# Attention's bulk transfers one an iteration from ScalarE's queue, and a bias product over 65 zero-padded rows

### Which function is being tuned?

```python
x = x + attention(ln_c(x))              # 8 heads of 32 along axis i: softmax(QK')V, sigmoid gate, Wo, bo
t = ln_t(x)                             # 16384 tokens of 128 channels
logits = t @ router_w.T                 # 8 experts; the two best, with weights that sum to 1
out = t
for e in range(8):
    h = gelu(t @ w1[e] + b1[e])
    y = h @ w2[e] + b2[e]
    out = out + combine[:, e:e + 1] * y
x = x + out
```

### Which lines change?

The blank records are written in 31 transfers of five chunks, one an iteration, where there were 16 of ten chunks, two an iteration; each waits for the one before, and the first scatter of each batch waits only for as many as it can reach. The loads of the w1 table leave SyncE's queue for ScalarE's: one side of one expert's records in each of iterations 8 to 21, where there were two in each of iterations 8 to 14. The loads of the w2 table go to ScalarE's queue as well: four in the last iteration and ten in the one behind it. `both` and `b2_pairs` get 65 partitions where they had 2: rows 2 to 64 of both are zero, and one more transfer fills those of the table from `blank`.

```diff
--- before.py
+++ after.py
@@ -110,7 +110,8 @@
         w1_pairs = sb("w1_pairs", [P, CLASSES * RECORD])
         b1_col = sb("b1_col", [P, EXPERTS])
         b2_split = sb("b2_split", [2, EXPERTS * P], F32R)
-        both = sb("both", [2, P], F32R)
+        BIAS_ROWS = 65
+        both = sb("both", [BIAS_ROWS, P], F32R)
         router_b1 = sb("router_b1", [2 * EXPERTS, P])
         router_t = sb("router_t", [P, EXPERTS])
 
@@ -187,7 +188,7 @@
 
 
         RING_IN, RING_OUT, RING_W, RING_Y, RING_T = 10, 4, 4, 4, 4
-        b2_pairs = sb("b2_pairs", [2, CLASSES * RECORD], F32R)
+        b2_pairs = sb("b2_pairs", [BIAS_ROWS, CLASSES * RECORD], F32R)
         rows_in = sb("rows_in", [P, RING_IN, ROW])
         sb("gap_to_qk_parts", [P, 150])
 
@@ -214,7 +215,7 @@
         t_bank, h_bank, y_bank = bank[:, 0:2, 0:P], bank[:, 2:4, 0:2 * P], bank[:, 4:8, 0:2 * P]
 
         wqkvg_in, small_in, wo_in, router_in = sem("wqkvg_in"), sem("small_in"), sem("wo_in"), sem("router_in")
-        b2_in, w1_in, w2_in, b2_pairs_in = sem("b2_in"), sem("w1_in"), sem("w2_in"), sem("b2_pairs_in")
+        b2_in, w1_in, w2_in, b2_pairs_in, b2_zeros_in = sem("b2_in"), sem("w1_in"), sem("w2_in"), sem("b2_pairs_in"), sem("b2_zeros_in")
         x_in = [sem("x_in_even"), sem("x_in_odd")]
         const_step, consts_ready = sem("const_step"), sem("consts_ready")
         minus_in = sem("minus_in")
@@ -244,7 +245,7 @@
         STACK_ROWS = 3 * HD + 1
         STACK_DMAS = 3 * QUAD
         EARLY_DMAS = 2
-        BLANK_AT_ONCE = 10
+        BLANK_AT_ONCE = 5
         BLANK_DMAS = -(-CHUNKS // BLANK_AT_ONCE)
         PAIRS_FROM_ITERATION = 8
         PAIR_DMAS = 2 * (EXPERTS - 1)
@@ -310,12 +311,6 @@
                 cut = slice(pair * TOK // 2, (pair + 1) * TOK // 2)
                 sp.wait_ge(ring_act, n)
                 sp.dma_start(stack[3 * HD:STACK_ROWS, g % 2, 0, :, cut], max_t[:, cut]).then_inc(max_in[pair], 16)
-
-            def load_pairs(table, matrices, a, loaded):
-                first, n = pairs_from(a)
-                records = table[:, first * RECORD:(first + n) * RECORD].rearrange("p (k r) -> p k r", r=RECORD)
-                sp.dma_start(records[:, :, 0:P], matrices[:, a:a + 1, :].broadcast_to([P, n, P])).then_inc(loaded, 16)
-                sp.dma_start(records[:, :, P:2 * P], matrices[:, a + 1:EXPERTS, :]).then_inc(loaded, 16)
 
             sp.wait_ge(x_in[0], 16)
             load(2)
@@ -344,25 +339,18 @@
                     place_maxima(g + 1, 0, act_read.of(g, "MT01"))
                 if g + 2 < GROUPS:
                     build_stacks(g + 2, EARLY_DMAS, STACK_DMAS)
-                if 0 <= g - PAIRS_FROM_ITERATION < EXPERTS - 1:
-                    load_pairs(w1_pairs, w1_map, g - PAIRS_FROM_ITERATION, w1_in)
-                if g == GROUPS - 2:
-                    sp.wait_ge(stack_in[0], stacked(GROUPS - 2))
-                    sp.wait_ge(stack_in[1], stacked(GROUPS - 1))
-                    for a in range(2):
-                        load_pairs(w2_pairs, w2_map, a, w2_in)
-                if g == GROUPS - 1:
-                    for a in range(2, EXPERTS - 1):
-                        load_pairs(w2_pairs, w2_map, a, w2_in)
 
             for g in range(GROUPS):
                 iteration(g)
 
             sp.wait_ge(b2_step, 4)
             sp.wait_ge(ring_dve, dve_read.of(GROUPS, "O"))
+            zeros = b2_pairs[2:BIAS_ROWS, :].bitcast(F32).rearrange("p (k r) -> p k r", r=RECORD // 2)
+            sp.dma_start(zeros, blank[2:BIAS_ROWS, 0:RECORD // 2].unsqueeze(1).broadcast_to([BIAS_ROWS - 2, 2 * CLASSES, RECORD // 2])
+                         ).then_inc(b2_zeros_in, 16)
             for a in range(EXPERTS - 1):
                 first, n = pairs_from(a)
-                records = b2_pairs[:, first * RECORD:(first + n) * RECORD].bitcast(F32).rearrange("p (k r) -> p k r", r=RECORD)
+                records = b2_pairs[0:2, first * RECORD:(first + n) * RECORD].bitcast(F32).rearrange("p (k r) -> p k r", r=RECORD)
                 split = b2_split[:, :].bitcast(F32).rearrange("p (e c) -> p e c", c=P)
                 sp.dma_start(records[:, :, 0:P], split[:, a:a + 1, :].broadcast_to([2, n, P])).then_inc(b2_pairs_in, 16)
                 sp.dma_start(records[:, :, P:2 * P], split[:, a + 1:EXPERTS, :]).then_inc(b2_pairs_in, 16)
@@ -398,7 +386,7 @@
                 pool.wait_ge(const_step, n + 2)
                 pool.sem_inc(consts_ready, 1)
                 nc.gpsimd.memset(ones16[:, :], 1.0).then_inc(const_step, 1)
-                nc.gpsimd.memset(both[:, :].bitcast(F32), 1.0).then_inc(const_step, 1)
+                nc.gpsimd.memset(both[:, :].bitcast(F32), 0.0).then_inc(const_step, 1)
                 nc.gpsimd.memset(keep[4][:, :], 1.0).then_inc(const_step, 1)
                 nc.gpsimd.memset(keep[2][:, :], 1.0).then_inc(const_step, 1)
                 nc.gpsimd.memset(chunk_end[:, 0:1], 0.0).then_inc(const_step, 1)
@@ -416,9 +404,10 @@
                 pool.wait_ge(const_step, n)
                 nc.gpsimd.affine_select(out=before16[:, :], in_=ones16[:, :], compare_op=ALU.is_gt, fill=0.0, base=0,
                                         pattern=[[1, P]], channel_multiplier=-1).then_inc(const_step, 1)
+                nc.gpsimd.memset(both[0:2, :].bitcast(F32), 1.0).then_inc(const_step, 1)
                 for k in (4, 2):
                     nc.gpsimd.memset(keep[k][:, :].rearrange("p (k c) -> p k c", c=k * COLS)[:, :, 0:1], 0.0).then_inc(const_step, 1)
-                n += EXPERTS + CLASSES + 2 + 3
+                n += EXPERTS + CLASSES + 2 + 4
                 pool.wait_ge(const_step, n)
                 pool.sem_inc(consts_ready, 1)
 
@@ -470,8 +459,9 @@
                 nc.gpsimd.tensor_tensor(tokens, tokens, wide(rstd[:, k, COLS:]), ALU.mult).then_inc(tn_ready, 1)
 
             def place_rows(m):
-                if m == 0:
-                    pool.wait_ge(blank_placed, 16 * BLANK_DMAS)
+                if m == BATCHES[batch_of(m)][0]:
+                    taken = (sum(BATCHES[batch_of(m)]) * COLS * P + CLASSES * (P - 1)) // P
+                    pool.wait_ge(blank_placed, 16 * -(-taken // BLANK_AT_ONCE))
                 pool.wait_ge(row_of_ready, batch_of(m) + 1)
                 pool.wait_ge(fields_sent, batch_of(m) + 1)
                 for c in range(COLS):
@@ -571,12 +561,21 @@
                 act.wait_ge(log_done, COLS * g + c + 1)
                 nc.scalar.activation(denom[:, c % 2], denom[:, c % 2], ACT.Exp, scale=-1.0).then_inc(gate_ready, 1)
 
-            def place_blanks(start):
-                act.wait_ge(consts_ready, 2)
-                for n in range(start, min(start + 2, BLANK_DMAS)):
-                    first, last = n * BLANK_AT_ONCE, min((n + 1) * BLANK_AT_ONCE, CHUNKS)
-                    act.dma_start(placed[first * P:last * P, :].rearrange("(t p) r -> p t r", p=P),
-                                  blank[:, :].unsqueeze(1).broadcast_to([P, last - first, ROW])).then_inc(blank_placed, 16)
+            def place_blanks(n):
+
+                if n == 0:
+                    act.wait_ge(consts_ready, 2)
+                else:
+                    act.wait_ge(blank_placed, 16 * n)
+                first, last = n * BLANK_AT_ONCE, min((n + 1) * BLANK_AT_ONCE, CHUNKS)
+                act.dma_start(placed[first * P:last * P, :].rearrange("(t p) r -> p t r", p=P),
+                              blank[:, :].unsqueeze(1).broadcast_to([P, last - first, ROW])).then_inc(blank_placed, 16)
+
+            def load_pairs(table, matrices, a, side, loaded):
+                first, n = pairs_from(a)
+                records = table[:, first * RECORD:(first + n) * RECORD].rearrange("p (k r) -> p k r", r=RECORD)
+                weights = matrices[:, a + 1:EXPERTS, :] if side else matrices[:, a:a + 1, :].broadcast_to([P, n, P])
+                act.dma_start(records[:, :, side * P:(side + 1) * P], weights).then_inc(loaded, 16)
 
             def first_share(b):
 
@@ -642,14 +641,26 @@
                     send_fields(batch_at(g, 5))
                 if here:
                     exponentials(g, 3)
+                if 0 <= g - PAIRS_FROM_ITERATION < PAIR_DMAS:
+                    load_pairs(w1_pairs, w1_map, *divmod(g - PAIRS_FROM_ITERATION, 2), w1_in)
+                if g == GROUPS - 1:
+                    act.wait_ge(stack_in[0], stacked(GROUPS - 2))
+                    act.wait_ge(stack_in[1], stacked(GROUPS - 1))
+                    for k in range(4):
+                        load_pairs(w2_pairs, w2_map, *divmod(k, 2), w2_in)
                 if next1:
                     project_v("V1", g + 1, count("V1"))
                     project_gate("G1", g + 1, count("G1"))
                     maxima("MT01", 0, count("MT01"))
                 if here:
                     gates(g, 2)
-                if 2 * g < BLANK_DMAS:
-                    place_blanks(2 * g)
+                if g < BLANK_DMAS:
+                    place_blanks(g)
+                if g == GROUPS:
```

(5 more changed lines are left out.)

### Where does the old version spend its time?

How to read it: one execution, slowest core, us unless ns; L and a number is a source line. 1 busy time by engine, 2 the same in 40 slices (tenths; PEclk the granted TensorE clock), 3 DMA queues, 4 the chain that set the end, 5 groups by cost and what they waited for, 6 DMA issues and landing times.

```text
span 1007.2 us, 25100 instructions
## 1 busy us (share of the span) xinstructions
PE 867.6 (86%) x8805; PEld 682.9 (68%) x8805; DVE 729.7 (72%) x1993; ACT 617.3 (61%) x1451; POOL 606.2 (60%) x696
## 2 busy tenths in 40 slices
PE   3788888889899989999999999897507999999996
PEld 2466666667677767777777777676405888888885
DVE  5666755767586888888888888977663677766674
ACT  2455555556476667766766666566215777777774
POOL 5433363333847558767776776586374666666665
PEclk9989888889798999999999999999657999999999
DMA  3555565655455544443453453345312333333320
GB/s 87 116 129 131 132 135 129 128 119 130 121 130 135 144 110 111 117 119 96 107 139 86 107 137 98 86 103 154 89 52 73 90 89 92 90 91 89 83 66 18
DMA packets 104490, 107.15 MB, mean 106 GB/s; under 512 B 15704, under 2 KB 71543, under 8 KB 104368
## 3 DMA queue, kind: packets, MB, share of 16 engines
q1 hardware_dynamic: 74512, 77.66, 32.2%
q0 software_dynamic: 9056, 17.14, 5.4%
q10 hardware_dynamic: 20800, 10.75, 5.3%
HBM read 27.15 MB, written 29.43 MB: 56 GB/s over the span
## 4 chain that ended last, share of the span: by engine, by line
PE 46%; DVE 17%; POOL 8%; SPq 8%; issue 7%; ACT 6%; DMA 6%; ACTq 1%; POOLq 0%
PE bank L1370 8%; SPq L305 7%; PE bank L1359 6%; DMA stack<-max_t 5%; PE bank L1366 4%; PE bank L1145 4%; PE bank L1138 4%; PE bank L1153 3%; POOL placed L479 3%; PE bank L1109 3%; PE bank L1201 3%; PE bank L1156 3%; POOL out_dram L514 2%; PE bank L1111 2%; PE bank L1110 2%
## 5 line engine op out<-in xcount | busy, mean ns | idle before, releaser
L787 DVE TENSOR_REDUCE row_max<-bank 128x8 bf16<-128x1024 f32 x128 | 156.1, 1219 | 80.7 <-PE bank L1138 80.6
L514 POOL DMA_INDIRECT out_dram<-result,rows_in x155 | 152.3, 983 | 90.7 <-issue 75.8
L444 POOL TENSOR_TENSOR rstd<-var_eps,pow_half 128x8 f32<-128x8 f32 (+1 forms) x36 | 55.0, 1528 | 251.1 <-DVE var_eps L758 230.0
L566 ACT ACTIVATE prob<-bank 128x1024 f32<-128x1024 f32 x128 | 131.1, 1024 | 100.9 <-PE bank L1145 100.5
L479 POOL DMA_INDIRECT placed<-payload,row_of x128 | 128.4, 1003 | 36.8 <-issue 36.5
L684 ACT ACTIVATE act_h<-bank,pair_w 128x128 f32<-128x128 f32 x310 | 96.8, 363 | 52.9 <-PE bank L1359 52.9
L539 ACT ACTIVATE qk_parts<-bank 128x512 bf16<-128x512 f32 x128 | 76.6, 598 | 85.7 <-PE bank L1111 83.0
L782 DVE TENSOR_TENSOR qk_parts<-bank,qk_parts 128x512 bf16<-128x512 f32 x128 | 87.6, 684 | 41.3 <-ACT qk_parts L539 33.8
L1145 PE MATMUL bank<-stack 97*128 97x128 bf16 x1024 | 84.2, 229 | 31.3 <-DMA stack<-max_t 31.2
L1370 PE MATMUL bank<-w_pairs,act_h 128*128 x620 | 110.8, 301 | 0.0
L1085 DVE SCALAR_TENSOR_TENSOR half_sum<-bank,rows_in,kept 128x128 f32<-128x128 f32 x155 | 54.3, 351 | 73.8 <-PE bank L1370 72.4
(11 more groups left out here) (154 smaller groups left out, 2032.5 us busy)
## 6 DMA issues: line engine op xcount, KB each, us to landing
stack<-qk_parts SPq DMA_DIRECT2D x384, 128.0 KB
rows_in<-placed SPq DMA_DIRECT2D x155, 66.5 KB, 1.9
placed<-blank ACTq DMA_DIRECT2D x15, 665.0 KB, 7.0
xres<-in_x_dram SPq DMA_DIRECT2D x32, 256.0 KB, 2.7
out_dram<-result,rows_in POOLq DMA_INDIRECT x155
placed<-payload,row_of POOLq DMA_INDIRECT x128, 3.0
w_pairs<-in_L_ffn_w_dram SPq DMA_DIRECT2D x4, 448.0 KB, 5.5
w_pairs<-in_L_ffn_w_dram SPq DMA_DIRECT2D x4, 384.0 KB, 5.4
```

The costliest lines, as they stand in the source:

```text
L514: nc.gpsimd.indirect_dma_start(out_rows, bass.IndirectOffsetOnAxis(ap=rows_in[:, t % RING_IN, NUMBER:ROW].bitcast(I32), axis=0), result[:, ...
L566: nc.scalar.activation(prob[:, c % 2], score_exp, ACT.Exp, scale=SCALE).then_inc(prob_ready, 1)
L787: nc.vector.tensor_reduce(row_max[:, c, :], score_max, AX_X, ALU.max).then_inc(max_done, 1)
```

### What were the times without the change?

| | us |
|---|---|
| median of 3 runs | 1011.54 (1009.37 to 1016.0) |
| profiled execution, its own time | 1008.96 |
| its span in the trace | 1007.2 |

### What happened to the run time?

The kernel now needs 6.1% less time.

The changed kernel takes 951.62 us in the median (947.41 to 953.53, 4 runs) beside 1012.84 us before (4 runs in this comparison): a ratio of 0.939, 95% interval 0.934 to 0.944. The profiled execution's span is 951.8 us, where it was 1007.2, 55.4 us less.

A forecast was written before the change was run, and what follows sets the result against it. TensorE was taken to bound the second stage, and GpSimd's scatter after the change. The sum was 1011.5 - 27 (bias product) - 20 (attention's transfers) + 3 (attention's end) = 967.5 us; predicted 967, range 938 to 998.

The forecast's parts named there:

- The bias product: Second stage: 65 partitions remove 0.39 us a chunk lost around the product; GpSimd then sets 1.28 us; 27 us gained.
- The bulk transfers of attention: First half of attention: smaller, rarer transfers take away about half of 43 us of TensorE's waits; 20 us net gained.
- the part that was to come back: Attention: bulk reaches iterations that had none, and 45 issues of about 0.7 us each stand ahead of t_hi on ScalarE.
- The end of attention: Attention's end: ten w2 issues ahead of the last token columns, on the path to the last scatters; 3 us lost.
- The way to the other side: Product costs the same over 65 rows, 45 ScalarE issues of 1.2 us delay t_hi: 1037 us; slower by over 1%: 0.05.

### Why was the prediction right in total, and which terms were off?

The prediction was 967 us, within 938 to 998, and 951.62 us came out, a gain of 61 us in the medians. The main cause is twofold. Attention ends 42.3 us earlier, since the blank records no longer go out in pairs of large transfers, behind which the issues on SyncE's queue and with them the small transfers that the scores wait for came late; and the second stage is 29.4 us shorter, because the bias product over 65 rows no longer holds up the run of weight loads. The stretch between them gives back 16.3 us. Of the three terms one was right and two were mis-sized with opposite signs, by 22.3 and by 13.3 us, so that the total came as near as it did is in part luck.

- **The bias product.** The prediction took 0.39 us a chunk as lost around a product over two partitions, for weight loads that cannot run ahead, a pace of GpSimd's scatter of 1.28 us as the new bound, and counted 27 us of a computed 33. With the padding alone the kernel took 973.88 us and the second stage 217.9 us instead of 246.7. TensorE's chunk, where nothing else held it, went from 1.51 to 1.12 us, as the sum of the slots said, though not slot by slot: the transpose's fell from 0.20 to 0.03 us, further than the 0.11 foreseen, and the bias product's from 0.31 to only 0.20. With 64 rows instead of 65 the slots were those of two rows, to 0.01 us, and the load of the product's weights began again with its matmul instead of ahead of it: 62 more rows change nothing, and the one after them everything. The computed 33 us came out as 29.4 since from scatter to scatter a chunk went from 1.50 to 1.32 us and not from 1.51 to 1.29: GpSimd does set the pace in most chunks, but in 33 VectorE also waited, 29.7 us in all, for a scatter to land and free one of four result buffers, and a small part of that reached GpSimd.
- **The bulk transfers of attention.** The prediction let smaller and rarer transfers take away about half of 43 us of TensorE's waits, less what comes back in later iterations, 20 us net. Attention ended 42.3 us earlier. From 20 to 360 us TensorE's waits for maxima and for t_lo fell from 42.7 to 16.0 us, more than half. The sum had no term for the clock, though the prediction named it as low there: it went from 0.89 to 0.99 between 60 and 360 us, by an estimate from the busy time worth another 26 us. And the part that was to come back, 31 issues of blanks and 14 of w1 in ScalarE's stream, did not: each took 0.35 to 0.39 us, where the issues of ten blank chunks took up to 2.45, and the last 16 iterations took 300 to 308 us in every kernel, with or without them. Most of the gain is the blanks': with them alone changed the kernel took 978.31 us and attention ended 34.7 us earlier. Moving the w1 loads alone gave 1006.4 us, a ratio of 0.993 to 1.000, not told from nothing; but with the blanks changed as well, moving the loads of w1 and w2 brought it to 963.78 us, and iterations 9 to 15, from where the kernel before begins to load w1, took 136.1 to 137.7 us in every kernel that had those loads moved and 143.2 to 150.1 in the others. How the gain divides into waits and clock was not tried apart, nor was the size of the blank transfers apart from their spacing.
- **The end of attention.** The prediction took 3 us as lost for ten w2 issues ahead of the last token columns. It was 16.3 us. The place was right and the size was not: the ten issues took 17.71 us of ScalarE, not 0.7 each, since the transfer of 1.8 MB of zeros was under way. Without the zeros they took 6.14 us and the stretch was 4.5 us longer than before; with the zeros but the w2 loads as before it was 0.7 us longer; together 16.3. With the ten loads put back on SyncE's queue, ahead of the zeros, the stretch was 13.1 us shorter and the kernel took 933.45 us (928.88 to 945.23), against 951.62 (947.41 to 953.53); by the ratios to the kernel before, 0.931 and 0.939, the difference is 8 us rather than 18. The prediction priced an issue from a quiet queue and left the zeros' transfer out of the sum altogether.
- **The way to the other side.** The prediction gave 1037 us if the product cost the same over 65 rows and each of 45 issues took 1.2 us in full. Neither came true; only the issues at the end were slow, 0.93 us each for the four w2 loads in the last iteration and 1.77 for the ten behind it.

The sum of the measured terms is 42.3 + 29.4 - 16.3 = 55.4 us, the difference of the spans of the two profiled runs; each has a spread of several us, as attention of one and the same form ended up to 10.4 us apart in two runs. The two parts do not add: the transfers alone give a ratio of 0.957 and the padding alone 0.968, together 0.926 if they were independent, and 0.939 was measured. The 0.013 between them is 13 us, with an uncertainty of some 10 us; by the marks of the traces the collision at the end of attention is 16.3 - 4.5 - 0.7 = 11.1 us, about as much.

### What carries over to other kernels?

Where matmuls of few contraction rows stand between full ones, read the starts of the slots and whether a weight load begins ahead of its matmul; zero rows that brought the product from 2 to 65 rows cost it no time here and returned the lead, 0.39 us a chunk, where 64 rows returned none. Bulk that nobody waits for is not free: while it was in flight the issues on another engine's queue took up to 11.05 us for ten instead of some 7, and the small transfer that is waited for stands behind them. Here it cost least in pieces of five chunks, one an iteration, and out of the queue that issues the awaited transfers. An issue is priced by what else is in flight: before moving ten loads into the stream of an engine that holds a link of the last chain, look for the other bulk transfer of that moment, and for the partition count of each.

### What did the runs show of the hardware that was not expected?

- The step lies between 64 and 65 contraction rows: 1.51 us a chunk with 2 and with 64 rows, 1.12 us with 65, the same 256 columns in each.
- A transfer of zeros over 62 partitions held the issue behind it for 68.46 us, the same over 63 partitions for 15.11 us (13.13 and 12.55 in two other kernels). One partition less, 4.5 to 5.5 times the hold.
- Ten issues of the same w2 loads took 17.71 us of ScalarE with that transfer over 63 partitions under way and 6.14 us without it.
- Ten issues of the stack transfers on SyncE's queue took 9.20 to 11.05 us in the iterations in which blank transfers of ten chunks went out from ScalarE's queue, and 6.54 to 7.91 us in the changed kernel.
